# Selective scan: the scan's input multiply is issued on GpSimd instead of VectorE

## The chip, the cores and the metric

One core of one Trainium2 chip. The metric is the device time of one execution in microseconds (us). A core has five engines that run their own instruction streams and meet at semaphores: PE (TensorE, matmuls), DVE (VectorE), ACT (ScalarE), POOL (GpSimd) and SP (SyncE, which here only issues DMAs).

## What is computed

A decoder layer over 2048 tokens of 256 channels: a Mamba block with a feed-forward part, a cross-attention over 1601 context tokens with 16 heads, and a soft mixture of 8 experts. The change lies in the Mamba block's selective scan:

```
A = -jnp.exp(A_log)                       # 512 channels x 16 states
def step(h, inp):
    d_t, u_t, b_t, c_t = inp
    dA = jnp.exp(d_t[..., None] * A)
    h = dA * h + (d_t * u_t)[..., None] * b_t[:, None, :]
    y = jnp.einsum('bdn,bn->bd', h, c_t)
    return (h, y)
...
y = selective_scan(u, delta, A, Bm, Cm) + u * D
y = y * jax.nn.silu(z)
```

## The kernel before

Channels lie on the 128 partitions in four blocks (`DB` = 4), time runs along the free dimension. The 2048 tokens are cut into `NC` = 4 chunks of `C` = 512. For each chunk, for each half of the channel blocks (`p`, `DP` = 2 blocks of 128 channels), for each of the 16 states (`n`) there is one step `w`; `NU` = 32 steps in a chunk, 128 in all, and `i` is the step's number in its chunk. The work of a step:

- ACT, `decays` (L552): exp(delta x A) into a PSUM bank, one for each of the two blocks, two steps ahead at most.
- DVE, `scan_input` (L847): `dbu[w % DR] = du x B`, where `du` is delta x u, [128, 2, 512] in SBUF, and B is a row of 512 values that a DMA has copied to all partitions (`bg`), used for both blocks through a broadcast view (`over`). `DR` = 3 buffers.
- DVE, `scan` (L864): two `tensor_tensor_scan` of 128x512, h = decay x h + dbu, with the decay in PSUM and dbu in SBUF; between them `carry_over` (L854) of the step before, a copy of two last columns, which keeps the state for the next chunk.
- DVE, `times_c` (L874) of the step before: the state x C, in SBUF.
- PE, `add_states` (L1308): sums the states into two PSUM banks by matmuls with the identity. For every fourth pair of states (`SUMMED`) POOL adds the two states first (`add_pair`, L425).

An order written out by hand puts the rest of the block between the steps: on DVE, at fixed `i`, the softplus steps (L811, L816, L822, L829), `du` (L837), the convolution (L797, L801), norms (L768 to L785, L897, L913), residuals and the gate (`gated`, L882) of this chunk or its neighbours. POOL's loop has, beside the adds, the reciprocal roots of the norms (L419): `layer_norm_root` at i=2 (chunk 0) and i=18, `second_root` at i=5, `first_root` at i=15. SP loads B and C rows two states at a time into two buffers each; a B load waits for `dbu_ready`, a C load for `hc_ready`. In the steps, DVE's order is

```
scan(w)
if w + 1 < NW_ALL:
    scan_input(w + 1)
if w >= 1:
    times_c(w - 1)
...
```

followed by what the fixed positions add. Semaphores count: `scan_done` two a step, `dbu_ready` one a step. The attention and the experts come after the Mamba block.

Of the kernel before, what the change touches and what calls it, by code (L numbers as in the profile page):

```python
# [13 lines left out]
ALU = mybir.AluOpType  # L14
# [32 lines left out]
BG = 2  # L47
# [11 lines left out]
DR = 3  # L59
# [20 lines left out]
def decoder_layer(nc, x_d, ctx_d, win_d, xproj_d, dtw_d, wout_d, w1_d, w2_d, wq_d, wk_d, wv_d, wo_d,  # L80
                  chan_d, scales_d, rows_d, slots_d, mw1_d, mw2_d, mb2_d, out_d, bc_scratch):
    with ExitStack() as ctx:
# [323 lines left out]
        @block.gpsimd  # L406
        def _(pool):
            pool.memset(ident[:, :], 0.0).then_inc(S["consts"], 1)
            pool.memset(ones[:, :], 1.0).then_inc(S["consts"], 1)
            pool.memset(mhalf[:, :], -0.5).then_inc(S["consts"], 1)  # L410
            pool.memset(flat(carry), 0.0).then_inc(S["consts"], 1)
            pool.memset(upad[:, :, 0:TAPS - 1], 0.0).then_inc(S["consts"], 1)
            pool.wait_ge(S["consts"], 1)
            pool.affine_select(out=ident[:, :], in_=ident[:, :], compare_op=ALU.not_equal, fill=1.0, base=0,
                               pattern=[[-1, P]], channel_multiplier=1).then_inc(S["consts"], 1)

            def rsqrt(dst, src, n):

                return pool.tensor_tensor(dst[:, 0:n], src[:, 0:n], mhalf[:, 0:n], ALU.pow)  # L419

            pool.wait_ge(S["consts"], 6)
            def add_pair(j):

                pool.wait_ge(S["hc_ready"], 2 * j + 2)
                pool.tensor_tensor(state(2 * j), state(2 * j), state(2 * j + 1), ALU.add).then_inc(S["pair_ready"], 1)  # L425

            def layer_norm_root(c):
                pool.wait_ge(S["ve1"], c + 1)
                rsqrt(rstd, ve, CT).then_inc(S["rs1"], 1)

            def first_root(c):
                pool.wait_ge(S["ms1"], c + 1)
                rsqrt(rstd2, ve2, CT).then_inc(S["rms1"], 1)

            def second_root(c):
                pool.wait_ge(S["ms2"], c + 1)
                rsqrt(rstd3, ve3, CT).then_inc(S["rms2"], 1)

            layer_norm_root(0)
            for c in range(NC):  # L440
                for i in range(NU):
                    w = c * NU + i
                    if w % 2 == 0 and w // 2 - 2 in SUMMED:
                        add_pair(w // 2 - 2)
                    if i == 2 and c == 0:
                        layer_norm_root(1)
                    if i == 5 and c >= 2:
                        second_root(c - 2)
                    if i == 15 and c >= 1:
                        first_root(c - 1)  # L450
                    if i == 18 and c + 2 < NC:
                        layer_norm_root(c + 2)
            second_root(NC - 2)
            first_root(NC - 1)
            pool.wait_ge(S["yz_ready"], NC * DP)
            pool.memset(vx, 0.0).then_inc(S["vx_init"], 1)
            pool.wait_ge(S["vx_init"], 1)
            pool.memset(vx[:, :, :, HD:HD + 1], 1.0).then_inc(S["vx_init"], 1)
            second_root(NC - 1)
            pool.wait_ge(S["rms2"], NC)  # L460
            pool.sem_inc(S["mamba_done"], 1)


            pool.wait_ge(S["ve3"], 1)
            rsqrt(rstd, ve, TT).then_inc(S["rs3"], 1)
            pool.wait_ge(S["rs3"], 1)
            pool.wait_ge(S["mamba_done"], ENGINES)
            pool.wait_ge(S["vx_init"], 2)
            pool.memset(kx[XR:XR + 1, :, :], 1.0).then_inc(S["vx_init"], 1)
            pool.wait_ge(S["vx_init"], 3)  # L470
            pool.memset(half[:, :], 0.5).then_inc(S["consts"], 1)
            pool.wait_ge(S["consts"], 7)
            pool.wait_ge(S["kx_in"], 16 * DK * len(TERMS))
            pool.wait_ge(S["kn_ps"], 1)
            pool.memset(arena[XR:XR + 1, qx_at:qx_at + NH * T // 2], 0.0).then_inc(S["vx_init"], 1)
            pool.wait_ge(S["vx_init"], 4)
            pool.wait_ge(S["bound_step"], 7)
            pool.tensor_tensor(bound[:, 1:2], bound[:, 0:1], half[:, :], ALU.pow).then_inc(S["root_ready"], 1)
            pool.wait_ge(S["root_ready"], 1)
            pool.wait_ge(S["ms4"], 1)  # L480
            rsqrt(rstd2, ve2, NE).then_inc(S["rms4"], 1)

            for n, (t0, t1) in enumerate(EARLY_LATE):
                pool.wait_ge(S["ve5"], n + 1)
                rsqrt(rstd[:, t0:t1], ve[:, t0:t1], t1 - t0).then_inc(S["rs5"], 1)
                pool.wait_ge(S["ms5"], n + 1)
                rsqrt(rstd2[:, t0:t1], ve2[:, t0:t1], t1 - t0).then_inc(S["rms5"], 1)
# [264 lines left out]
        def _(dve):  # L752
# [84 lines left out]
                dve.tensor_tensor(flat(du[:, DP * p:DP * p + DP]), flat(delta[:, DP * p:DP * p + DP]),  # L837
                                  flat(channels_of(c, p)), ALU.mult).then_inc(S["du_ready"], 1)

            def scan_input(w):  # L840

                c, p, n = step(w)
                if n == 0:
                    dve.wait_ge(S["du_ready"], c * DP + p + 1)
                if n % BG == 0:
                    dve.wait_ge(b_in[w // BG % 2], 16 * (w // BG // 2 + 1))
                dve.tensor_tensor(dbu[:, w % DR], du[:, DP * p:DP * p + DP], over(bg[:, w // BG % 2, n % BG], DP),  # L847
                                   ALU.mult).then_inc(S["dbu_ready"], 1)

            def carry_over(w):  # L850

                c, p, n = step(w)
# [77 lines left out]
            step_size(0, 0)  # L930
            step_channels(0, 0)
            dve.wait_ge(S["w_mamba"], 16 * 6)
            scan_input(0)
            for c in range(NC):
                more = c + 1 < NC
                for i in range(NU):
                    w = c * NU + i
                    scan(w)
                    if w + 1 < NW_ALL:
                        scan_input(w + 1)  # L940
                    if w >= 1:
                        times_c(w - 1)
                    if c == 0:
                        if i == 1:
                            norm_stats(1)
                        if i == 2:
                            norm_moments(1)
                            norm_variance(1)
                        if i == 4:
                            normed_input(1)  # L950
                    if i == 2 and c >= 2:
                        second_residual(c - 2)
                    if i == 3 and c:
                        gated(c - 1, 1)
                    if i == 4 and c >= 2:
                        second_mean(c - 2)
                    if i == 6:
                        step_rounded(c, 1)
                        if c >= 2:
                            second_norm(c - 2)  # L960
                    if i == 7:
                        step_rest(c, 1)
                        if c >= 2:
                            mamba_out(c - 2)
                    if i == 8:
                        step_sum(c, 1)
                        step_size(c, 1)
                    if i == 9:
                        step_channels(c, 1)
                    if i in (9, 10, 11, 12) and more:  # L970
                        convolution(c + 1, i - 9)
                    if i == 13 and more:
                        conv_keep(c + 1)
                    if i in (12, 13) and c:
                        first_residual(c - 1, i - 12)
                    if i == 14 and c:
                        first_mean(c - 1)
                    if c + 2 < NC:
                        if i == 15:
                            norm_stats(c + 2)  # L980
                        if i == 16:
                            norm_moments(c + 2)
                            norm_variance(c + 2)
                        if i == 20:
                            normed_input(c + 2)
                    if i == 17 and c:
                        first_norm(c - 1)
                    if i == 19:
                        gated(c, 0)
                    if more:  # L990
                        if i == 24:
                            step_rounded(c + 1, 0)
                        if i == 25:
                            step_rest(c + 1, 0)
                        if i == 26:
                            step_sum(c + 1, 0)
                        if i == 27:
                            step_size(c + 1, 0)
                        if i == 28:
                            step_channels(c + 1, 0)  # L1000
# [759 lines left out]
```

## Time and profile before

| | us |
|---|---|
| median of 3 runs | 1756.85 |
| lowest, highest | 1754.22, 1757.03 |
| profiled execution | 1756.85 |
| its span in the profile | 1754.8 |
| busy in the span: PE, DVE | 1365.7, 944.0 |
| busy in the span: ACT, POOL | 905.4, 103.0 |

The profile lists each engine's operations with start and duration. An operation that waits inside for something other than a semaphore is listed as busy; waits at a semaphore are idle time. DVE's next operation is listed from a little before the end of the last. A group "line engine op, out<-in" gives the count, the busy time, the mean of one, and the idle time before them with what ended it.

### The profile page before, as it was taken

The page shows a single profiled execution, that of the slowest core. Times are in us where ns is not written, and L with a number is a line of the kernel's source. Part 1 is how long each engine was busy: PE and PEld are TensorE (multiplying, and loading weights), DVE is VectorE, ACT ScalarE, POOL GpSimd, SP SyncE. Part 2 cuts the span into 40 slices and gives each one's busy share as a digit, 9 for nine tenths or more (in the row PEclk, how much of TensorE's full clock was granted, in tenths as well). Part 3 has the DMA queues.
Part 4 walks back from the last instruction along what each step waited for, and adds up shares of the span by engine and source line. Part 5 has one row for each costly group of instructions (what it writes and reads, how often), then busy time and mean ns, then how long its engine had stood idle before and what let it go on. Part 6 is the DMA issues. An engine that isn't in the chain of part 4 may idle for free.

```text
span 1754.8 us, 15133 instructions
## 1 busy us (share of the span) xinstructions
PE 1365.7 (78%) x5511; PEld 637.4 (36%) x5511; DVE 944.0 (54%) x1213; ACT 905.4 (52%) x1164; POOL 103.0 (6%) x49
## 2 busy tenths in 40 slices
PE   6466547578766865489963499999999997989999
PEld 2122113134322432245541122322323223558887
DVE  4999999999999999981371100100101005461001
ACT  4424423454435642251142499899898991761310
POOL 0000000000000000001143000000000001000000
PEclk9577778889877987799976599999999996989999
DMA  5322222223222222311089600000000000010801
GB/s 186 96 72 97 96 96 72 89 103 98 72 72 97 96 96 93 99 60 49 24 87 104 65 1 1 1 1 1 0 0 0 0 0 0 1 48 1 335 1 48
DMA packets 35630, 107.94 MB, mean 62 GB/s; under 512 B 3650, under 2 KB 14146, under 8 KB 32915
## 3 DMA queue, kind: packets, MB, share of 16 engines
q1 hardware_dynamic: 35572, 107.19, 22.4%
q8 instruction: 34, 0.56, 0.1%
q14 instruction: 24, 0.20, 0.0%
HBM read 93.60 MB, written 2.36 MB: 55 GB/s over the span
## 4 chain that ended last, share of the span: by engine, by line
PE 43%; DVE 31%; ACT 10%; issue 9%; DMA 4%; SPq 1%; POOL 1%; DVEq 0%; ACTq 0%; POOLq 0%
PE ps L1549 9%; PE ps L1534 9%; DVE arena L864 8%; DVE arena L847 7%; DVE arena L874 6%; ACT arena L691 6%; PE ps L1308 4%; PE ps L1658 3%; DMA arena<-arena 3%; PE ps L1699 3%; PE ps L1353 2%; PE ps L1687 2%; PE ps L1676 2%; PE ps L1344 1%; PE ps L1253 1%
## 5 line engine op out<-in xcount | busy, mean ns | idle before, releaser
L691 ACT ACTIVATE arena<-ps,bound 128x1024 f32<-128x1024 f32 (+1 forms) x416 | 421.1, 1215 | 26.7 <-PE ps L1534 26.7
L1308 PE MATMUL ps<-arena,ident 128*128 128x512 f32 x452 | 273.4, 749 | 187.7 <-DVE arena L874 103.0
L864 DVE TENSOR_TENSOR_SCAN arena<-ps,arena 128x512 f32<-128x512 f32 x256 | 322.3, 1272 | 10.8 <-ACT ps L552 10.7
L552 ACT ACTIVATE ps<-arena 128x512 f32<-128x512 f32 x256 | 171.4, 688 | 268.4 <-DVE arena L864 266.5
L1534 PE MATMUL ps<-arena 97*128 (+3 forms) x832 | 218.9, 385 | 23.2 <-issue 21.2
L1549 PE MATMUL ps<-arena 128*32 128x512 f32 (+1 forms) x1664 | 222.8, 608 | 1.1 <-ACT arena L691 0.9
L1308 PEld LDWEIGHTS ps<-arena,ident 128*128 128x128 f32 x452 | 99.7, 234 | 340.6 <-DVE arena L874 142.1
L1132 DVE COPY arena<-ps 128x512 f32<-128x512 f32 x16 | 11.1, 691 | 356.2 <-PE ps L1549 356.2
L874 DVE TENSOR_TENSOR arena<-arena 128x1024 f32<-128x1024 f32 x128 | 155.2, 1213 | 0.0
L847 DVE TENSOR_TENSOR arena<-arena 128x1024 f32<-128x1024 f32 x128 | 152.9, 1194 | 0.1
L1534 PEld LDWEIGHTS ps<-arena 97*128 97x128 bf16 (+1 forms) x832 | 67.5, 99 | 227.5 <-ACT arena L691 140.6
L1239 PE MATMUL ps<-ident,arena 128*128 128x128 f32 x392 | 58.6, 291 | 39.2 <-DVE arena L1042 13.7
L1297 PE MATMUL ps<-arena 128*128 128x512 f32 x32 | 29.2, 1065 | 72.6 <-DVE arena L882 72.6
L419 POOL TENSOR_TENSOR rstd<-ve,mhalf 128x4 f32<-128x4 f32 (+3 forms) x18 | 23.5, 1307 | 911.5 <-DVE ve L1157 470.3
L1239 PEld LDWEIGHTS ps<-ident,arena 128*128 128x128 f32 x392 | 45.2, 147 | 74.5 <-issue 58.0
L1253 PE MATMUL ps<-arena 128*128 128x512 f32 x128 | 64.1, 648 | 7.6 <-DVE arena L887 6.8
L1549 PEld LDWEIGHTS ps<-arena 128*32 128x32 f32 (+1 forms) x1664 | 32.9, 108 | 95.5 <-ACT arena L691 78.3
L1344 PE MATMUL ps<-arena 128*128 128x512 f32 x128 | 61.5, 629 | 0.7 <-ACT arena L563 0.7
L1353 PE MATMUL ps<-arena 128*128 128x256 f32 x256 | 59.1, 384 | 3.1 <-ACT arena L568 3.1
L1658 PE MATMUL ps<-arena 128*128 128x257 f32 x256 | 58.6, 393 | 2.5 <-ACT arena L737 2.5
L425 POOL TENSOR_TENSOR arena<-arena 128x1024 f32<-128x1024 f32 x15 | 36.7, 2446 | 399.6 <-DVE arena L874 399.6
L1623 PE MATMUL ps<-arena 128*128 128x512 f32 x128 | 59.6, 610 | 0.0
(178 smaller groups left out, 1441.8 us busy)
## 6 DMA issues: line engine op xcount, KB each, us to landing
arena<-bc_scratch SPq DMA_DIRECT2D x128, 512.0 KB, 4.3
arena<-in_mw SPq DMA_DIRECT2D x16, 1024.0 KB, 8.3
arena<-arena SPq DMA_DIRECT2D x48, 128.0 KB, 15.1
arena<-arena SPq DMA_DIRECT2D x12, 400.2 KB, 16.4
arena<-in_w SPq DMA_DIRECT2D x2, 1024.0 KB
out<-xt SPq DMA_DIRECT2D x4, 512.0 KB, 2.9
xt<-in_x SPq DMA_DIRECT2D x1, 1536.0 KB
arena<-in_ctx SPq DMA_DIRECT2D x1, 1200.8 KB, 7.6
```

Source lines behind the costliest of these rows:

```text
L552: act.activation(decay_bank(w, x), delta[:, d], ACT.Exp, scale=neg_a[:, d, n:n + 1]).then_inc(S["da_ready"], 1)
L691: act.activation(flat(prob[0:n, v % 2, 2 * h:2 * h + 2]), ps[0:n, 2 * (r % 3):2 * (r % 3) + 2, :].rearrange("p a b -> p (a b)"), ACT.Exp, ...
L847: dve.tensor_tensor(dbu[:, w % DR], du[:, DP * p:DP * p + DP], over(bg[:, w // BG % 2, n % BG], DP), ALU.mult).then_inc(S["dbu_ready"], 1)
L864: dve.tensor_tensor_scan(state(w)[:, x], decay_bank(w, x), dbu[:, w % DR, x], carry[:, d, n:n + 1], ALU.mult, ALU.add).then_inc(S["scan_do ...
L874: dve.tensor_tensor(state(w), state(w), over(cg[:, w // BG % 2, n % BG], DP), ALU.mult).then_inc(S["hc_ready"], 1)
L1239: return pe.transpose(dst, src, ident[:, :])
L1253: last = mm(dst, win[:, k, tok(o)], a0t[:, k], start=(k == 0), stop=(k == DK - 1))
L1308: last = mm(bank(x), ident[:, :], state(2 * j + s)[:, x], start=False, stop=(j % HP == HP - 1 and (j in SUMMED or s == 1)))
L1353: mm(acc, gate[:, f, tok(i)], w2[:, f], start=(f == 0), stop=False)
L1534: last = mm(ps[0:n, 2 * (r % 3) + x, :], kx[0:XR + 1, head, b * P:b * P + n], qx[0:XR + 1, head, c * C:c * C + C] if first else qx[0:XR + ...
L1549: last = mm(ps[2 * HD * x:2 * HD * x + 2 * HD, 6 + g % 2, :], vx[0:n, b, G * g + x, :], prob[0:n, v % 2, x], start=(b == 0), stop=(b == KB ...
L1658: last = mm(ps[:, 4 + x if x < 4 else x - 4, 0:DM + 1], lg[:, t, tok(x)], xn[:, t, :], start=(t == 0), stop=(t == TT - 1))
```

## The change

`scan_input` moves from DVE's stream to POOL's, in front of whatever POOL does at step `w`. DVE no longer issues it. On POOL it needs one wait that DVE had by its own order: that the scans of step w-3, which read the same one of the three `dbu` buffers, are done. Operands, values and buffers are the same.

```
--- before.py
+++ after.py
@@ -419,6 +419,18 @@
                 return pool.tensor_tensor(dst[:, 0:n], src[:, 0:n], mhalf[:, 0:n], ALU.pow)
 
             pool.wait_ge(S["consts"], 6)
+            def scan_input(w):
+
+                c, p, n = step(w)
+                if n == 0:
+                    pool.wait_ge(S["du_ready"], c * DP + p + 1)
+                if n % BG == 0:
+                    pool.wait_ge(b_in[w // BG % 2], 16 * (w // BG // 2 + 1))
+                if w >= DR:
+                    pool.wait_ge(S["scan_done"], DP * (w - DR + 1))
+                pool.tensor_tensor(dbu[:, w % DR], du[:, DP * p:DP * p + DP], over(bg[:, w // BG % 2, n % BG], DP),
+                                   ALU.mult).then_inc(S["dbu_ready"], 1)
+
             def add_pair(j):
 
                 pool.wait_ge(S["hc_ready"], 2 * j + 2)
@@ -440,6 +452,7 @@
             for c in range(NC):
                 for i in range(NU):
                     w = c * NU + i
+                    scan_input(w)
                     if w % 2 == 0 and w // 2 - 2 in SUMMED:
                         add_pair(w // 2 - 2)
                     if i == 2 and c == 0:
@@ -837,16 +850,6 @@
                 dve.tensor_tensor(flat(du[:, DP * p:DP * p + DP]), flat(delta[:, DP * p:DP * p + DP]),
                                   flat(channels_of(c, p)), ALU.mult).then_inc(S["du_ready"], 1)
 
-            def scan_input(w):
-
-                c, p, n = step(w)
-                if n == 0:
-                    dve.wait_ge(S["du_ready"], c * DP + p + 1)
-                if n % BG == 0:
-                    dve.wait_ge(b_in[w // BG % 2], 16 * (w // BG // 2 + 1))
-                dve.tensor_tensor(dbu[:, w % DR], du[:, DP * p:DP * p + DP], over(bg[:, w // BG % 2, n % BG], DP),
-                                   ALU.mult).then_inc(S["dbu_ready"], 1)
-
             def carry_over(w):
 
                 c, p, n = step(w)
@@ -930,14 +933,11 @@
             step_size(0, 0)
             step_channels(0, 0)
             dve.wait_ge(S["w_mamba"], 16 * 6)
-            scan_input(0)
             for c in range(NC):
                 more = c + 1 < NC
                 for i in range(NU):
                     w = c * NU + i
                     scan(w)
-                    if w + 1 < NW_ALL:
-                        scan_input(w + 1)
                     if w >= 1:
                         times_c(w - 1)
                     if c == 0:
```

## Rows read from the trace of the kernel before

**Rows 1.** The page: span, busy tenths in 40 slices of 43.9 us.
```profile
span 1754.8 us, 15133 instructions
PE   6466547578766865489963499999999997989999
DVE  4999999999999999981371100100101005461001
```

**Rows 2.** Windows: busy us (and count) of PE, PEld, DVE, ACT, POOL; clock.
```profile
42.00:750.00 708.00, 444.49 (x948) 197.46 (x949) 694.81 (x779) 298.18 (x439) 44.74 (x23) 0.79 0.27 89
```

**Rows 3.** Waits from 60 to 740 us: who, for whom, total, times, longest.
```profile
ACT ps L552 <- DVE arena L864: 249.5, 130, 5.7
```

**Rows 4.** Timeline, DVE, one plain step: start, duration, operation.
```profile
705.38 1.27 DVE L864 TENSOR_TENSOR_SCAN arena<-ps,arena 128x512 f32<-128x512 f32 x1
706.58 0.14 DVE L854 COPY arena<-arena 128x2 f32<-128x2 f32 x1
706.63 1.27 DVE L864 TENSOR_TENSOR_SCAN arena<-ps,arena 128x512 f32<-128x512 f32 x1
707.82 1.20 DVE L847 TENSOR_TENSOR arena<-arena 128x1024 f32<-128x1024 f32 x1
708.94 1.21 DVE L874 TENSOR_TENSOR arena<-arena 128x1024 f32<-128x1024 f32 x1
710.07 1.27 DVE L864 TENSOR_TENSOR_SCAN arena<-ps,arena 128x512 f32<-128x512 f32 x1
```

**Rows 5.** Groups from 60 to 740 us, and all of POOL's L425 (min/median/max).
```profile
L864 DVE TENSOR_TENSOR_SCAN arena<-ps,arena 128x512 f32<-128x512 f32 x232 | 292.2, 1272 | 10.7 <-ACT ps L552 10.7
...
L847 DVE TENSOR_TENSOR arena<-arena 128x1024 f32<-128x1024 f32 x117 | 139.7, 1194 | 0.0
...
L854 DVE COPY arena<-arena 128x2 f32<-128x2 f32 x116 | 32.3, 278 | 0.0
...
L425 POOL TENSOR_TENSOR arena<-arena x15: 2338/2345/2727, 82.8 to 741.1; 128x1024 f32<-128x1024 f32 x15
```

**Rows 6.** Timeline around the add at 137.97 us.
```profile
136.67 1.22 DVE L874 TENSOR_TENSOR arena<-arena 128x1024 f32<-128x1024 f32 x1
...
137.81 1.27 DVE L864 TENSOR_TENSOR_SCAN arena<-ps,arena 128x512 f32<-128x512 f32 x1
...
137.97 2.34 POOL L425 TENSOR_TENSOR arena<-arena 128x1024 f32<-128x1024 f32 x1 [52.45 <-DVE arena L874]
139.00 1.33 DVE L854 COPY arena<-arena 128x2 f32<-128x2 f32 x1
```

**Rows 7.** Timeline around the add at 324.91 us.
```profile
324.91 2.34 POOL L425 TENSOR_TENSOR arena<-arena 128x1024 f32<-128x1024 f32 x1
324.94 2.33 DVE L854 COPY arena<-arena 128x2 f32<-128x2 f32 x1
```

**Rows 8.** Timeline around the add at 457.92 us, and four undisturbed multiplies.
```profile
457.76 0.68 DVE L811 TENSOR_SCALAR arena<-arena 128x1024 f32<-128x1024 f32 x1
...
457.92 2.72 POOL L425 TENSOR_TENSOR arena<-arena 128x1024 f32<-128x1024 f32 x1 [11.82 <-DVE arena L874]
...
458.36 3.75 DVE L913 SCALAR_TENSOR_TENSOR arena<-arena,rstd,scales 128x256 f32<-128x256 f32 x4
...
714.76 1.66 DVE L897 SCALAR_TENSOR_TENSOR arena<-arena,rstd,scales 128x256 f32<-128x256 f32 x4
```

**Rows 9.** Timeline, DVE: convolution's operations, and `gated`.
```profile
302.71 0.54 DVE L797 TENSOR_SCALAR arena<-arena,chan 128x512 f32<-128x512 f32 x1
...
303.28 2.32 DVE L801 SCALAR_TENSOR_TENSOR arena<-arena,chan 128x512 f32<-128x512 f32 x3
...
725.72 1.22 DVE L882 TENSOR_TENSOR arena<-ps,arena 128x1024 f32<-128x1024 f32 x1
```

**Rows 10.** A variance and root (timeline), and the scratch loads (DMA issues).
```profile
62.75 1.01 POOL L419 TENSOR_TENSOR rstd<-ve,mhalf 128x4 f32<-128x4 f32 x1 [53.30 <-DVE ve L778]
...
arena<-bc_scratch SPq DMA_DIRECT2D x128, 512.0 KB, 4.3
```

More of the change, by code:

```diff
@@ L421, in _, with scan_input @@
             pool.wait_ge(S["consts"], 6)
+            def scan_input(w):
+                c, p, n = step(w)
+                if n == 0:
+                    pool.wait_ge(S["du_ready"], c * DP + p + 1)
+                if n % BG == 0:
+                    pool.wait_ge(b_in[w // BG % 2], 16 * (w // BG // 2 + 1))
+                if w >= DR:
+                    pool.wait_ge(S["scan_done"], DP * (w - DR + 1))
+                pool.tensor_tensor(dbu[:, w % DR], du[:, DP * p:DP * p + DP], over(bg[:, w // BG % 2, n % BG], DP),
+                                   ALU.mult).then_inc(S["dbu_ready"], 1)
             def add_pair(j):
@@ L442, in _ @@
                     w = c * NU + i
+                    scan_input(w)
                     if w % 2 == 0 and w // 2 - 2 in SUMMED:
@@ L838, in step_channels @@
                                   flat(channels_of(c, p)), ALU.mult).then_inc(S["du_ready"], 1)
[L840 to L848, printed above, removed]
             def carry_over(w):
@@ L932, in _ @@
             dve.wait_ge(S["w_mamba"], 16 * 6)
-            scan_input(0)
             for c in range(NC):
@@ L938, in _ @@
                     scan(w)
-                    if w + 1 < NW_ALL:
-                        scan_input(w + 1)
                     if w >= 1:
```

## The prediction

> **What bounds the kernel now.** I read the page's head and its 40 slices first [rows 1]: up to about slice 18 VectorE (DVE) reads 9 almost throughout, while TensorE (PE) reads 4 to 8. That is the Mamba stage, and the change lies wholly in it. Behind it PE reads mostly 9, and nothing is edited there. The windows [rows 2] say the same in numbers: in the 708 us from 42 to 750, DVE is busy 694.8 us, PE 444.5, ScalarE (ACT) 298.2, GpSimd (POOL) 44.7. The waits show who is late: ACT's decays wait 249.5 us for DVE's scans [rows 3], while the scans wait 10.7 us in all for the decays (the idle time in [rows 5]). So in this stage time is what DVE issues, one step of the scan (`w`) after the other.
>
> One plain step is in [rows 4]: scan 705.38, copy 706.58, scan 706.63, `scan_input` 707.82, `times_c` 708.94, next scan 710.07. Issue to issue: 1.20, 0.05, 1.19, 1.12, 1.13, together 4.69 us. Durations overlap by some 0.07 us, so I use the spacings.
>
> The decisive rows are the 15 existing big POOL operations, `add_pair` [rows 5]: median 2345 ns, for a 128x1024 add of two SBUF operands, where DVE takes 1.2 us. What happens on DVE beside one of them is in [rows 6]: the add runs 137.97 to 140.31; the scan issued at 137.81 takes its usual 1.27; the copy at 139.00, usually 0.14, takes 1.33 and ends with the add. In the worst case [rows 7] a copy issued 0.03 us after the add takes 2.33: they end at 327.27 and 327.25. So a scan (one operand in PSUM) runs beside a POOL operation, and the copy does not. The third case [rows 8] has DVE operations with two SBUF operands, and shows who goes first: `step_rounded` (L811, a fast operation, 0.68 us for 1024 columns) is issued at 457.76, POOL's add at 457.92 takes 2.72 instead of 2.34 (0.38 of it a wait for DVE), and then the four L913 multiplies, queued on DVE since 458.36, take 3.75. Four operations of the same kind and size take 1.66 elsewhere. So POOL, which waited, got in ahead of DVE's next instruction, and that was shut out for 3.75 - 1.66 = 2.09 us.
>
> The Trainium skill has this as a rule (SBUF — State Buffer, "Who interferes with whom"): a VectorE instruction with two SBUF inputs, or in a two-port mode, and a GpSimd instruction that reads SBUF exclude each other, for the whole instruction of whichever came first. By that rule the moved multiply is no free work beside DVE, and the trace agrees: 2.09 us of shut-out for a 2.34 us add.
>
> **The change, part by part.** Removed from DVE: 128 `scan_input`, 128 x 1.12 (spacing; the duration is 1194 ns, [rows 5]) = 143.4 us, all on the path. Added to POOL: 128 multiplies of the same shape, called G(w) below. The trace has no POOL multiply with a broadcast operand; the nearest row is the add, 2.34 us, and I take that. Bounds: 1.19 below (what DVE takes), 2.73 above (the add with its wait in it). 128 x 2.34 = 300 us, so POOL has room; what matters is whom each shuts out.
>
> When does G(w) come? It waits for both scans of w-3, so it is released at the end of step w-3's second scan. `times_c` is already issued by then (1.19 after the scan's issue, the scan takes 1.27), and a semaphore reaches POOL about 0.08 later (137.89 to 137.97, [rows 6]). So `times_c` goes first, G waits for it (its listed duration should be near 2.34 + 1.05 = 3.4), and takes over when it ends, as in [rows 8]. The price depends on what DVE has next. There are 125 such steps (w-3 = 0 to 124; `i` is the step in the chunk):
> - Next is a scan, then the copy: 73 steps. The copy would come 1.19 later, so the cost is 2.09 - 1.19 = 0.90; the copy in [rows 6] lost 1.19 (there POOL started slightly later). I take 1.0: 73.0. This includes i=6, where the add goes first and G behind it.
> - Next is an operation with two SBUF operands or a fast copy/scale: i=7, 8, 9 in four chunks, i=24 to 28 in three, i=17 in three, and two with small copies and scales (i=13 and 16): 32 steps at the whole 2.09 = 66.9.
> - Next is L797, one SBUF operand, 0.57 from its issue to that of L801, which has two [rows 9]: i=10, 11, 12 in three chunks, 9 x (2.09 - 0.57) = 13.7.
> - Next are 1.1 us or more with one operand in PSUM, or a single operand (`gated`, listed 1.22 [rows 9]; statistics, input norm, `second_residual`), and then a scan: 11 steps at 0, as 1.1 + 1.19 covers 2.09.
>
> Sum 153.6. Start: G(0) takes 2.34 where 1.12 was, which is 1.2 more, and G(2) shuts out the first copies for some 2.1: 3.3. At i=2 of chunk 0, POOL stops for `layer_norm_root(1)` ahead of G(3), and DVE issues the variance only at the end of that very step: 1.01 (root [rows 10]) + 2.34 and two hand-overs of 0.08 = 3.5, which is 2.5 above its price. The ten other roots in the loop make POOL wait for a DVE result one or two steps ahead of the multiply that is queued behind; with the ring of three that still comes in time, but two G then follow closely and the root's 1.01 may keep the port: 0 to 1.01 each, I take half, 5. The 15 adds stay. They now have a G right behind them on POOL's queue. If the copy gets in between, nothing is added; if not, the copy waits a further 1.19. No row shows it: 0 to 1.2, I take 0.5, 7.5.
>
> The b loads wait for `dbu_ready`, which POOL now gives earlier relative to DVE; its input is needed two steps ahead of the scan, and a load lands in 4.3 us [rows 10] with two buffers, some 9 us apart. I cost that at nothing; the cover is POOL's own lead. PE waits for pair sums, with six state buffers between; it had 708 - 444.5 = 264 us without work, so nothing there either. ACT's decays wait for scans as before.
>
> 153.6 + 3.3 + 2.5 + 5 + 7.5 = 171.9 added, 143.4 removed: +28.5. The profiled execution took 1756.85, which is the median itself: 1785.4. With the ends taken together (0.90 a plain step, no price for adds and roots: -20; 1.19, full adds and roots: +29), the forecast's own range is 1766 to 1815.
>
> **Rivals.**
> - *DVE keeps the port.* If DVE's queued instruction goes ahead of the waiting POOL, G moves to the next scan and the 32 + 9 steps cost 1.0 instead of 2.09 and 1.52: 35 + 5 less, 1746. For it: nothing; against it [rows 8]. It decides where the 41 steps average under 1.27 us instead of 1.97, 28.5 us less.
> - *No exclusion for this multiply.* Then the 143 us go, less 3 at the start: 1617, and PE, busy 444 of what would be 568 us, still has room. The copies of [rows 6, 7] speak against it.
> - *POOL gets in ahead of `times_c`.* The margin is about 0.15 us. If the multiply is granted first, `times_c` is shut out whole, with no scan to cover it: 125 x 2.09 = 261 in place of 153.6: 1893. Against it [rows 8]: the DVE operation with that same head start went first.
> - *The multiply is slower than the add.* Every 0.1 us is 12.5 us. At 2.34 + 0.47 (a fifth more) it is +59: 1844. That kinds differ on POOL is shown by the root, 1.01 us for four columns [rows 10]. The Trainium skill (GPSIMD Engine Reference, "4.1 Engine selection") puts add, mul and max together at about twice VectorE's time; by it the sum stays, and no run here has yet shown the multiply.
>
> **How the numbers follow.** Forecast 0.68, DVE keeps the port 0.10, no exclusion 0.04, POOL first 0.08, slow multiply 0.10. The time is the forecast's, 1785. The range 1745 to 1844 takes in the first rival and the slow multiply and leaves out the second and the third (1617 and 1893), 0.12 together, and a little of the tails. Runs of this kernel spread from 1754.2 to 1757.0, so 0.2% (3.5 us) is about what can be told. Faster: most of the first rival, all of the second, 0.13. Same: the rest of the first and the forecast's low tail, 0.07. Slower: 0.80.
>
> **What the new profile would show.** L854's copy (mean 278 ns, [rows 5]) near 1 us or more; L874's mean unchanged at about 1.21 us [rows 4] if DVE goes first there, near 3.3 us if POOL does; L816, L822, L829, L837 and L801's first with 2 us added; L864 unchanged at 1272; the POOL multiply listed at 3.3 to 3.5 us for waiting; a plain step at 4.5 to 4.8 instead of 4.69; DVE busy share as high as before, because a shut-out counts as busy. Behind the stage nothing moves. I would be wrong if the multiply's undisturbed time is not 2.3, if the order at a hand-over differs, or if DVE comes to stand still for `dbu_ready` in many steps instead of in one.

## The result, and the profile after

The changed kernel takes 1783.43 us in the median of 4 runs (1782.74 to 1787.45), beside 1755.53 before on the same chip: a ratio of 1.0164, 95% interval 1.0144 to 1.0183. It is 1.6% slower. The forecast was 1785, with its own range 1766 to 1815.

The page of the changed kernel: span, and the busy tenths of DVE and POOL in 40 slices. Its line numbers differ: L431 is the moved multiply, L437 the adds (before L425), L565 the decays (L552), L857 the copy (L854), L867 the scans (L864), L877 `times_c` (L874), L885 `gated` (L882); the lines from L768 to L837 are 13 higher.

```profile
span 1782.1 us, 15188 instructions
...
DVE  4899998999999999994082200100101005452001
...
POOL 0646564465635556660153000000000001000000
```

The stretch of the Mamba stage, which is 27 us longer; columns as in [rows 2]:

```profile
42.00:777.00 735.00, 453.21 (x942) 198.66 (x943) 714.90 (x656) 297.70 (x438) 415.17 (x146) 0.77 0.25 87
```

POOL went from 44.7 to 415.2 us of busy time, and DVE, from which 143 us of work were taken, from 694.8 to 714.9. DVE still sets the pace. The groups from 60 to 767 us (count, busy us, mean ns, idle before them) say where its time is now; [rows 5] has those from 60 to 740 us of the kernel before:

```profile
L431 POOL TENSOR_TENSOR arena<-arena 128x1024 f32<-128x1024 f32 x118 | 359.8, 3056 | 221.6 <-DVE arena L867 221.6
L867 DVE TENSOR_TENSOR_SCAN arena<-ps,arena 128x512 f32<-128x512 f32 x231 | 292.0, 1271 | 15.2 <-ACT ps L565 9.5 <-POOL arena L431 5.8
...
L877 DVE TENSOR_TENSOR arena<-arena 128x1024 f32<-128x1024 f32 x116 | 155.4, 1340 | 0.0
...
L857 DVE COPY arena<-arena 128x2 f32<-128x2 f32 x115 | 79.6, 692 | 0.0
...
L810 DVE TENSOR_SCALAR arena<-arena,chan 128x512 f32<-128x512 f32 x12 | 24.7, 2061 | 0.0
...
L850 DVE TENSOR_TENSOR arena<-arena 128x1024 f32<-128x1024 f32 x7 | 23.6, 3366 | 0.0
...
L885 DVE TENSOR_TENSOR arena<-ps,arena 128x1024 f32<-128x1024 f32 x7 | 8.5, 1209 | 0.0
```

The scans are as long as before. The copy's mean went from 278 to 692 ns, `times_c` from about 1.2 to 1.34 us, the convolution's first tap (L810) from 0.54 [rows 9] to 2.06 us, the product `du` (L850) from 1.2 to 3.37. `gated` (L885), with its operand in PSUM, kept 1.21 us. None of it is listed as idle time: an instruction that is shut out counts as busy.

A plain step (timeline: start, duration), to be read beside [rows 4, 6]:

```profile
749.78 1.19 DVE L877 TENSOR_TENSOR arena<-arena 128x1024 f32<-128x1024 f32 x1
...
749.93 3.24 POOL L431 TENSOR_TENSOR arena<-arena 128x1024 f32<-128x1024 f32 x1 [3.99 <-DVE arena L867]
750.89 1.27 DVE L867 TENSOR_TENSOR_SCAN arena<-ps,arena 128x512 f32<-128x512 f32 x1
...
752.09 1.11 DVE L857 COPY arena<-arena 128x2 f32<-128x2 f32 x1
...
753.11 1.27 DVE L867 TENSOR_TENSOR_SCAN arena<-ps,arena 128x512 f32<-128x512 f32 x1
...
754.30 1.19 DVE L877 TENSOR_TENSOR arena<-arena 128x1024 f32<-128x1024 f32 x1
```

The multiply is released while `times_c` runs, waits in its own listed 3.24 us (2.34 of work) until `times_c` is done, and runs beside the next scan; the copy behind that scan takes 1.11 us instead of 0.14. From one `times_c` to the next it is 4.52 us where it was 4.69 [rows 4]. In a step with softplus work, as at the step that computes `du`, nothing covers the multiply:

```profile
624.44 1.19 DVE L877 TENSOR_TENSOR arena<-arena 128x1024 f32<-128x1024 f32 x1
...
624.60 3.24 POOL L431 TENSOR_TENSOR arena<-arena 128x1024 f32<-128x1024 f32 x1 [3.60 <-DVE arena L867]
625.56 3.36 DVE L850 TENSOR_TENSOR arena<-arena 128x1024 f32<-128x1024 f32 x1
```

The 3.36 us of L850 are 2.15 more than its usual 1.21.

### The profile page after: what moved, and what is told of

The parts are those of the page before. It is cut to its first block, busy times and chain, and to the rows that moved or that the text cites. A ratio compares the mean times of both kernels' runs of the same rounds, so it can differ in the third digit from the quotient of the medians.

```text
span 1782.1 us, 15188 instructions
## 1 busy us (share of the span) xinstructions
PE 1375.9 (77%) x5511; PEld 639.2 (36%) x5511; DVE 963.8 (54%) x1085; ACT 904.8 (51%) x1164; POOL 490.5 (28%) x177
## 4 chain that ended last, share of the span: by engine, by line
PE 40%; DVE 33%; ACT 11%; issue 9%; DMA 4%; SPq 1%; POOL 1%; DVEq 0%; ACTq 0%; POOLq 0%
PE ps L1549 9%; PE ps L1534 9%; DVE arena L867 8%; DVE arena L877 8%; ACT arena L704 6%; DVE arena L857 3%; DMA arena<-arena 3%; PE ps L1658 3%; PE ps L1699 3%; PE ps L1308 2%; PE ps L1353 2%; PE ps L1676 2%; PE ps L1687 2%; PE ps L1239 1%; DVE arena L835 1%
## 5 line engine op out<-in xcount | busy, mean ns | idle before, releaser
L431 POOL TENSOR_TENSOR arena<-arena 128x1024 f32<-128x1024 f32 x128 | 388.5, 3042 | 265.3 <-DVE arena L867 228.2
L1308 PE MATMUL ps<-arena,ident 128*128 128x512 f32 x452 | 278.3, 759 | 204.9 <-DVE arena L877 120.4
L704 ACT ACTIVATE arena<-ps,bound 128x1024 f32<-128x1024 f32 (+1 forms) x416 | 420.8, 1213 | 27.3 <-PE ps L1534 27.3
L565 ACT ACTIVATE ps<-arena 128x512 f32<-128x512 f32 x256 | 172.1, 688 | 319.6 <-DVE arena L867 317.8
L867 DVE TENSOR_TENSOR_SCAN arena<-ps,arena 128x512 f32<-128x512 f32 x256 | 323.5, 1271 | 17.7 <-ACT ps L565 9.5
L877 DVE TENSOR_TENSOR arena<-arena 128x1024 f32<-128x1024 f32 x128 | 170.8, 1335 | 0.0
L1239 PE MATMUL ps<-ident,arena 128*128 128x128 f32 x392 | 60.5, 296 | 39.9 <-DVE arena L1042 13.7
L857 DVE COPY arena<-arena 128x2 f32<-128x2 f32 x128 | 89.3, 698 | 0.0
L1297 PE MATMUL ps<-arena 128*128 128x512 f32 x32 | 29.0, 1059 | 68.6 <-DVE arena L885 68.6
L1253 PE MATMUL ps<-arena 128*128 128x512 f32 x128 | 68.0, 681 | 7.3 <-DVE arena L890 6.5
L1344 PE MATMUL ps<-arena 128*128 128x512 f32 x128 | 63.5, 647 | 0.7 <-ACT arena L576 0.7
L1623 PE MATMUL ps<-arena 128*128 128x512 f32 x128 | 59.5, 609 | 0.0
```

The lines of the kernel that those rows point to most:

```text
L431: pool.tensor_tensor(dbu[:, w % DR], du[:, DP * p:DP * p + DP], over(bg[:, w // BG % 2, n % BG], DP), ALU.mult).then_inc(S["dbu_ready"], 1)
L565: act.activation(decay_bank(w, x), delta[:, d], ACT.Exp, scale=neg_a[:, d, n:n + 1]).then_inc(S["da_ready"], 1)
L704: act.activation(flat(prob[0:n, v % 2, 2 * h:2 * h + 2]), ps[0:n, 2 * (r % 3):2 * (r % 3) + 2, :].rearrange("p a b -> p (a b)"), ACT.Exp, ...
L857: dve.tensor_copy(carry[:, DP * p:DP * p + DP, n:n + 1], state(w)[:, :, C - 1:C]).then_inc(S["carry_done"], 1)
L867: dve.tensor_tensor_scan(state(w)[:, x], decay_bank(w, x), dbu[:, w % DR, x], carry[:, d, n:n + 1], ALU.mult, ALU.add).then_inc(S["scan_do ...
L877: dve.tensor_tensor(state(w), state(w), over(cg[:, w // BG % 2, n % BG], DP), ALU.mult).then_inc(S["hc_ready"], 1)
```

## Experiments

All are compared with the kernel before, run on the same chip (1755 to 1757 us).

**Both halves apart.** First, the multiply left out on both engines; the scans read `du` itself, so the product with B is missing from the output, and the waits that hung on it hang on `scan_done` or `du_ready`:

```
-    scan_input(w)
...
-    dve.tensor_tensor_scan(state(w)[:, x], decay_bank(w, x), dbu[:, w % DR, x],
+    dve.tensor_tensor_scan(state(w)[:, x], decay_bank(w, x), du[:, d],
```

> The multiply by B is left out on both engines: the scans read du itself, so its values are not the layer's. My theory: the saving from taking it off VectorE is real and complete, and all that the change lost came back as shut-outs: about 1755.5 - 143 = 1612 us, a plain step of 3.57 us, copies at 0.14 us. The rival, that another engine bounds the stage once VectorE is relieved, expects 1640 us or more, with VectorE idle for ScalarE's decays or for sums of states.

Measured: 1635.74 us (ratio 0.9316, 0.9286 to 0.9346), 120 less than before and 24 above the 1612 expected. The last scan is issued at 651.7 instead of 780.9 us, 129 earlier; of the 143 expected some 13 went into more waiting for the decays (23.7 us against 10.8). The attention's first exponential comes 117 us earlier (879.5 against 996.3), so 12 more were lost behind the stage, where VectorE's waits for the feed-forward part of the last chunks on TensorE grow from 55.1 to 68.4 us. So 120 of the 143 us are real in this order of DVE's instructions; the rest goes, as the rival has it, to waits for other engines.

Second, the multiply on DVE kept, and the same product computed once more on POOL into a spare buffer (stored as bfloat16) that nothing reads:

```
+    if w >= 3:
+        pool.wait_ge(S["scan_done"], DP * (w - 2))
...
+    pool.tensor_tensor(spare, du[:, DP * p:DP * p + DP], over(bg[:, w // BG % 2, n % BG], DP),
+                       ALU.mult).then_inc(S["loose_ready"], 1)
```

> VectorE keeps its multiply and GpSimd computes the same product into a spare buffer that nothing reads (stored as bfloat16), released when both scans of w-3 are done: the addition alone. If the price of a GpSimd multiply were one amount wherever it lands, the loss would be the 171 us of the change: 1927 us. By my theory the price hangs on what VectorE has next: now its own multiply runs at the release, GpSimd takes over behind it, and times_c, which has two SBUF operands, is shut out whole in nearly every step: 125 x 2.09 = 261 us, with the starts 265 to 275: about 2020 us; times_c near 3.2 us in the mean, the copies back at 0.14.

Measured: 1992.13 us (ratio 1.1346, 1.1323 to 1.1369), 236 more than before. The halves don't add up to the change: -120 and +236 against +28. The price hangs on the neighbour. Here the timeline shows DVE's own multiply (L866), POOL's (L436), and `times_c` (L893):

```profile
709.10 1.19 DVE L866 TENSOR_TENSOR arena<-arena 128x1024 f32<-128x1024 f32 x1
709.26 3.25 POOL L436 TENSOR_TENSOR arena<-arena 128x1024 bf16<-128x1024 f32 x1 [4.73 <-DVE arena L883]
...
710.22 3.37 DVE L893 TENSOR_TENSOR arena<-arena 128x1024 f32<-128x1024 f32 x1
```

`times_c` has a median of 3357 ns here, and every softplus operation keeps 1.21 to 1.22 us, since POOL is done before they come. The mean of `times_c` is 2723, not the 3.2 us expected, since in some steps the multiply met a copy or DVE's own multiply instead; in all the expectation was 28 us too high. It was still nearer than the rival's 1927, one price wherever the multiply lands.

**Where the multiply lands.** One number altered in the changed kernel:

```
-    pool.wait_ge(S["scan_done"], DP * (w - DR + 1))
+    pool.wait_ge(S["scan_done"], DP * (w - DR + 1) + 1)
```

> The changed kernel with one number altered: the GpSimd multiply waits for the first of the two scans of step w-2 instead of for the second of w-3. By my theory the copy is already issued, the multiply runs beside the second scan (1.19 us) and shuts out times_c for about 1.0 to 1.1 us in every step, and what stands behind times_c (softplus, convolution, norms) runs undisturbed: 125 x 1.05 + 8 = 139 us of losses in place of 171: about 1751 us, 32 us under the changed kernel. If the loss does not depend on where the multiply lands, it stays at 1783.

Measured: 1758.46 us (ratio 1.0015, 1.0004 to 1.0026), 25 us under the changed kernel, where 32 were expected. The timeline: copy, scan, POOL's multiply, `times_c`:

```profile
621.01 0.14 DVE L857 COPY arena<-arena 128x2 f32<-128x2 f32 x1
621.06 1.27 DVE L867 TENSOR_TENSOR_SCAN arena<-ps,arena 128x512 f32<-128x512 f32 x1
...
621.16 2.35 POOL L431 TENSOR_TENSOR arena<-arena 128x1024 f32<-128x1024 f32 x1 [2.35 <-DVE arena L867]
...
622.25 2.34 DVE L877 TENSOR_TENSOR arena<-arena 128x1024 f32<-128x1024 f32 x1
```

The multiply takes 2.35 us here, as it doesn't have to wait; its median over all 128 is 2345 ns, the add's exactly [rows 5]. It overlaps the second scan, and `times_c` pays 1.1 us in nearly every step (mean 2267 ns), while L810 keeps 537 ns and L850 1212. The same 128 multiplies, moved by half a step, cost 25 us less.

**Who shuts out whom.** POOL fills the buffer instead of multiplying (the product with B is missing from the output):

```
-    pool.tensor_tensor(dbu[:, w % DR], du[:, DP * p:DP * p + DP], over(bg[:, w // BG % 2, n % BG], DP),
-                       ALU.mult).then_inc(S["dbu_ready"], 1)
+    pool.memset(dbu[:, w % DR], 0.01).then_inc(S["dbu_ready"], 1)
```

> The changed kernel with the GpSimd multiply replaced by a fill of the same 128x1024 buffer, which reads nothing (the product by B is left out). A fill should take about 0.87 us (6656 columns take 5.64). If every GpSimd operation shuts out these VectorE operations, the fill waits for times_c like the multiply (listed at 1.9 us), and the softplus operations behind it lose about 0.8 us each. If only a GpSimd operation that reads shuts out VectorE's two-operand ones, the fill starts beside times_c, is listed at 0.87 us, and times_c and softplus keep 1.21 us; copies and fast scalar operations could still lose.

Measured in a single run: 1634.43 us, about the same as with no multiply at all. The timeline shows `times_c`, the fill and the next softplus operation:

```profile
561.87 1.20 DVE L876 TENSOR_TENSOR arena<-arena 128x1024 f32<-128x1024 f32 x1
...
562.00 0.95 POOL L431 MEMSET arena<- 128x1024 f32 x1 [4.81 <-DVE arena L866]
562.98 1.21 DVE L834 TENSOR_TENSOR arena<-arena 128x1024 f32<-128x1024 f32 x1
```

The fill starts and ends beside a `times_c` that takes its usual 1.20 us. So a POOL operation that only writes does no harm to `times_c`, which reads two operands from SBUF; it is POOL's reading that collides with them. The fill ended before the softplus product began and before a scalar operation came, so of those it says nothing. A few copies met a fill, where a root had delayed it:

```profile
441.01 0.95 POOL L431 MEMSET arena<- 128x1024 f32 x1
441.06 0.93 DVE L856 COPY arena<-arena 128x2 f32<-128x2 f32 x1
441.11 1.28 DVE L866 TENSOR_TENSOR_SCAN arena<-ps,arena 128x512 f32<-128x512 f32 x1
```

The copy is listed until the fill ends (0.93 us instead of 0.14), but the scan behind it starts 0.05 us later as always, and so the fill costs DVE nothing. Behind a multiply the scan starts only when the copy is done (753.11, above). Only two fills in a row cost something: with both from 380.03 to 381.87, the scan issued at 380.13 is listed 1.76 us and the next `times_c` comes at 382.00, some 0.7 us late.

The convolution's first tap has one tensor operand and yet lost 2 us. Was it the weight and bias, which it reads from SBUF?

```
-    dve.tensor_scalar(out, upad[:, d, j:j + C], conv_w[:, d, j:j + 1],
-                      ch("conv_b")[:, d:d + 1], ALU.mult, ALU.add)
+    dve.tensor_scalar(out, upad[:, d, j:j + C], 0.5 if c == 3 else conv_w[:, d, j:j + 1],
+                      0.0 if c >= 2 else ch("conv_b")[:, d:d + 1], ALU.mult, ALU.add)
```

> The changed kernel with the convolution's first tap in three forms, to see what makes it lose 2.0 us though it has one tensor operand: chunks 0 and 1 as they are (weight and bias read from SBUF, one value a partition), chunk 2 with weight from SBUF and bias 0, chunk 3 with 0.5 and 0 as constants (so the convolution's values are not the layer's there). If the values read from SBUF make it contend, chunk 3's first taps keep 0.54 us or less beside the GpSimd multiply and chunk 1's take 2.6. If any such scalar operation contends, chunk 3's are 2 us longer too; they may also run faster, as the softplus one does with constants (0.68 us for 1024 columns).

Measured in a single run: 1784.65 us. With two constants, undisturbed (the first tap of chunk 3, behind `du`) and beside the multiply:

```profile
508.74 0.41 DVE L810 TENSOR_SCALAR arena<-arena 128x512 f32<-128x512 f32 x1
...
514.98 2.57 DVE L810 TENSOR_SCALAR arena<-arena 128x512 f32<-128x512 f32 x1
```

The constants make it faster (0.41 us instead of 0.48 to 0.54), and it is shut out like the others, 2.57 us in all three forms. What the scalar operation reads beside its tensor is not the cause. Why it contends, and the statistics (last section) or the scan, also with one SBUF tensor, do not, these runs leave open.

**Covering the multiply.** If the price is what POOL's 2.2 us are not covered by, two scans in a row (2.39 us) should cover them. The copy is moved behind both scans, and `times_c` comes a step later so that it needn't wait for it:

```
     for x in range(DP):
...
-        if x == 0 and w >= 1:
-            carry_over(w - 1)
+    if w >= 1:
+        carry_over(w - 1)
...
-    if w >= 1:
-        times_c(w - 1)
+    if w >= 2:
+        times_c(w - 2)
...
-    if w % 2 == 0 and w // 2 - 2 in SUMMED:
-        add_pair(w // 2 - 2)
+    if w % 2 == 0 and w // 2 - 3 in SUMMED:
+        add_pair(w // 2 - 3)
```

> The changed kernel with VectorE's order in a step changed from scan, copy, scan, times_c(w-1) to scan, scan, copy, times_c(w-2). By my theory the GpSimd multiply (about 2.2 us) is then hidden beside two scans (2.39 us), the copies fall from 0.70 us in the mean to about 0.15, and only the shut-outs of softplus, convolution and norms stay, 93 us: 1612 + 93 + 8 + some 10 for the adds = about 1723 us. A rival in which the multiply costs its turn wherever it stands expects no gain over 1783.

Measured: 1779.02 us (ratio 1.013, 1.0113 to 1.0147): 56 us over the expectation. The cover works, as this step shows (`times_c`, POOL's multiply, the two scans in one row, the copy at 0.14, 3.55 us to the next `times_c`):

```profile
633.09 1.22 DVE L877 TENSOR_TENSOR arena<-arena 128x1024 f32<-128x1024 f32 x1
...
633.26 3.25 POOL L431 TENSOR_TENSOR arena<-arena 128x1024 f32<-128x1024 f32 x1 [0.31 <-DVE arena L867]
634.22 2.45 DVE L867 TENSOR_TENSOR_SCAN arena<-ps,arena 128x512 f32<-128x512 f32 x2
...
636.59 0.14 DVE L857 COPY arena<-arena 128x2 f32<-128x2 f32 x1
```

but the gain was given back. The waits of the stretch from 60 to 760 us:

```profile
PE ps L1309 <- POOL arena L437: 135.9, 13, 17.6
...
DVE arena L867 <- ACT ps L565: 37.5, 15, 5.6
```

TensorE waits 135.9 us for POOL's pair sums (before, from 60 to 740 us: 79.3), in order, and its other work behind them comes late. ScalarE waits for that (for TensorE's L1254, before L1253, 86.9 us instead of 25.1), and the scans for ScalarE, 44.4 us over the whole stage instead of 10.8. Behind the stage 14 us more are lost: from the last scan to the attention's first exponential it is 229.6 us (1019.9 - 790.3) instead of 215.4.

Without that lateness: the copy made by ScalarE, `times_c` and the adds where they were.

```
+    act.wait_ge(S["scan_done"], DP * (w + 1))
+    act.activation(carry[:, DP * p:DP * p + DP, n:n + 1], state(w)[:, :, C - 1:C],
+                   ACT.Copy).then_inc(S["carry_done"], 1)
```

> The changed kernel with the carry copy of each step made by ScalarE instead of VectorE, so that two scans follow each other and times_c stays where it was. In the run that moved the copy behind both scans on VectorE and delayed times_c by a step, plain steps fell to about 3.55 us, but the time only to 1779: TensorE then waited in order for GpSimd's pair sums, and ScalarE for TensorE. If that lateness, which the delayed times_c and adds brought, was the cause, this run shows the gain: 1636 (no multiply at all) + 93 (softplus, convolution and norms still shut out) + 8 at the start + some 15 for the adds = about 1750 us. If the hidden multiply does not help for another reason, it stays at 1775 or more.

Measured: 1759.02 us (ratio 1.0023, 1.0004 to 1.0041), 20 under the run above and 9 over the expectation. Softplus and convolution are shut out as before (the product `du` takes 3098 ns in the mean), and one wait is new: `times_c` waits 52.0 us for ScalarE's copies, in 19 places.

Then all of it: `times_c` last in its step, the multiply released by it, the roots moved.

```
+    if w >= DR + 1:
+        pool.wait_ge(S["hc_ready"], w - DR)
...
-    if w >= 1:
-        times_c(w - 1)
...
     step_channels(c + 1, 0)
+    if w >= 1:
+        times_c(w - 1)
```

> As the run with the copy on ScalarE, and with times_c put last in its step, behind softplus, convolution and norms, the GpSimd multiply released by times_c, and the roots taken one or two positions later in GpSimd's order. The multiply then always has two scans (2.39 us) beside it. By my theory nearly all shut-outs go: 1636 + 8 + 15 adds at 1.1 = about 1660 us, under both kernels. The rival, that GpSimd's multiply costs VectorE its time wherever it lands, or that lateness of other engines takes it back, expects 1720 or more.

Measured: 1648.87 us (ratio 0.9390, 0.9368 to 0.9412), faster than before by 6.1% and 11 us under the expectation. POOL's multiply now lies beside the two scans, and the product behind them (L862) loses 0.08 us:

```profile
577.76 1.22 DVE L881 TENSOR_TENSOR arena<-arena 128x1024 f32<-128x1024 f32 x1
578.89 2.45 DVE L873 TENSOR_TENSOR_SCAN arena<-ps,arena 128x512 f32<-128x512 f32 x2
...
579.12 2.35 POOL L433 TENSOR_TENSOR arena<-arena 128x1024 f32<-128x1024 f32 x1 [3.69 <-DVE arena L881]
...
581.26 1.29 DVE L862 TENSOR_TENSOR arena<-arena 128x1024 f32<-128x1024 f32 x1
```

Of the shut-outs little is left: `times_c` has a mean of 1350 ns, 0.14 us too much, and the first tap is back at 525 ns. The fast softplus operation (L836) still takes 1633 ns in the mean instead of 683.

Is it the order alone? The kernel before, with its multiply on DVE and only this order:

```
-    if x == 0 and w >= 1:
-        carry_over(w - 1)
...
-    if w >= 1:
-        times_c(w - 1)
...
+    if w >= 1:
+        times_c(w - 1)
```

> The kernel before, with VectorE's multiply where it was, and only the order of the fast kernel: the carry copy on ScalarE, times_c last in its step. If the order were worth the gain by itself, it would come near 1650. By my theory it removes only 128 copies at 0.05 us of spacing (6 us) and the copies' shut-outs by the adds (some 15), and the gain comes from the covered multiply: 1735 to 1755 us, less what VectorE waits for ScalarE's copies.

Measured: 1739.07 us (ratio 0.9896, 0.9854 to 0.9938; four runs from 1727.8 to 1746.0), within the 1735 to 1755 expected. The order gives about 16 of the 108 us; the other 92 or so come with the multiply on POOL under its cover, the roots moved included.

Three variants of the fast kernel, for what is left: the 15 sums on TensorE (`SUMMED = []`), the copy on POOL ahead of each multiply, and both.

> The run with cover, and the 15 pair sums moved from GpSimd to TensorE. In the run with cover the multiply that follows an add on GpSimd's queue shut out times_c or its neighbours (17.5 us on times_c). If that is worth its time, 1649 - 17 = 1632 us; if TensorE, which gets 60 more matmuls of 0.76 us, is by now near the bound, no gain or a loss of up to 20 us.

Measured: 1641.32 us (0.9345, 0.9332 to 0.9359), 8 us gained where 17 were expected. The stage itself gains them: its last scan is issued 18.5 us earlier (654.9 against 673.4). But the attention's first exponential comes only 9.9 earlier (880.1 against 890.0), so half is lost behind the stage.

```
+    if w >= 3:
+        carry_over(w - 3)
     scan_input(w)
```

> The run with cover, and the carry copy on GpSimd in front of each multiply instead of on ScalarE. times_c waited 32.6 us for ScalarE's copies, behind its table loads. GpSimd is free of these, but its copy (some 0.15 us) goes in front of the multiply and pushes it out of the cover of the two scans by about as much: -33 + 128 x 0.1 to 0.15 = 1629 to 1635 us, if GpSimd's small copy is not dearer than that; at 0.5 us it is 1660 or more.

Measured: 1647.50 us (0.9377, 0.9363 to 0.9391), not the 1629 to 1635 expected: the waits for ScalarE's copies are gone, but the scans wait 13.4 us for the decays in their place, and `times_c` is busy for 12.3 us more (185.0 against 172.7). The last scan is issued 14.5 us earlier (658.9 against 673.4), about what was expected of the stage; the attention's first exponential comes 2.2 us earlier (887.8 against 890.0). So most of the missing gain is lost behind the stage; what holds it there was not tested.

> Both last steps together: carry copy on GpSimd, all pair sums on TensorE. Each alone gave 1641 (sums) and 1647.5 (copy) against 1649 with neither. If they add: about 1639 to 1640 us; if the adds were what delayed GpSimd's copies, 1630 to 1635; if TensorE is the bound by then, 1641 again.

Measured: 1625.94 us (0.9268, 0.9252 to 0.9283), the fastest of the study, 7.3% under the kernel before, and 10 us under the kernel with no multiply in the old order. It lies under all three expectations: without the adds `times_c` is busy for 162.8 us instead of the 185.0 with POOL's copies and adds. How fast the kernel before would be with the adds on TensorE and the copy on POOL was not measured, so the share of the multiply in the 7.3% is not known. A plain step (`times_c`, POOL's copy waiting for it, two scans, the multiply; the next DVE operation comes at 566.73):

```profile
563.15 1.29 DVE L881 TENSOR_TENSOR arena<-arena 128x1024 f32<-128x1024 f32 x1
...
563.30 1.19 POOL L440 COPY arena<-arena 128x2 f32<-128x2 f32 x1
...
564.36 2.44 DVE L873 TENSOR_TENSOR_SCAN arena<-ps,arena 128x512 f32<-128x512 f32 x2
564.61 2.35 POOL L433 TENSOR_TENSOR arena<-arena 128x1024 f32<-128x1024 f32 x1
```

## Why the prediction was right, and where it was off

The mechanism held: the moved multiply and DVE's operations with two SBUF operands exclude each other, and the price is what DVE has next. Of the rivals, *DVE keeps the port* is refuted by L850 above, *no exclusion* by the copies, *POOL gets in ahead of `times_c`* by its median of 1194 ns in the changed kernel, *the multiply is slower* by 2345 ns undisturbed. That the price depends on the neighbour, and isn't one amount for each multiply, is shown by the three places where it was put: behind `times_c` 1783, beside the second scan 1758, beside both scans 1649.

The sum can be checked by comparing DVE's lines in the two traces (after minus before, busy time in the Mamba stage):

| term | predicted | measured |
|---|---|---|
| scan and copy next, adds, roots, the second start | 73.0 + 7.5 + 5 + 2.1 = 87.6 | copies 54.2, `times_c` 15.6: 69.8 |
| two operands or fast scalar next | 66.9 | softplus and `du` 55.9, norms 10.3, history copy 2.1: 68.3 |
| convolution next | 13.7 | 18.3 |
| one operand or PSUM next | 0 | 6.1 |
| G(0), the stall at i=2 | 1.2 + 2.5 = 3.7 | idle 6.9, scans 1.2: 8.1 |
| sum | 171.9 | 170.6 |
| removed, 128 x 1.12 | 143.4 | not read from these lines |

With the 143.4 as forecast, 170.6 - 143.4 = 27.2, and the span grew by 27.3. The run without the multiply supports the 143.4: its last scan came 129.2 us earlier after 12.9 us more of waiting, 142.1 together. That the total is so close is partly luck: four terms were too low, by 16.5 us together, and one too high, by 17.8.

- The step that failed is the class of one-operand operations. I let the first tap (L797) and the input norm (L785) run beside the multiply. Both are shut out whole: nine taps at 2.03 (18.3 instead of 13.7), and three norms at 2.03 (6.1 instead of 0). I had read "one SBUF operand" as the condition; the trace of before had shown only a scan beside POOL. The input norm at 74.83 takes 3.41 us where four operations took 1.38:

```profile
64.72 1.28 DVE L867 TENSOR_TENSOR_SCAN arena<-ps,arena 128x512 f32<-128x512 f32 x1 [3.43 <-POOL arena L431]
...
74.83 3.41 DVE L798 TENSOR_SCALAR arena<-xt,mv,rstd 128x256 f32<-128x256 f32 x4
```

- The plain steps were too many. A lengthened copy loses 1.11 - 0.14 = 0.97 us, near the 1.0 taken. But I counted 73 steps with a scan next (those at i=6 among them), and the trace has a scan right behind `times_c` in 55 places; 48 of their copies take 1.1 to 1.3 us, which costs 48 us.
- The roots cost more than the 5 us taken. A root stands ahead of a multiply on POOL and waits for DVE's mean or moments, so the multiply starts about as the copy is issued, and the copy waits for its whole length. Seven copies take 2.3 us in this way, 1.2 more than a plain one, 8 together. The rows below show one: root (726.92), multiply (727.91), copy (727.95).
- The adds cost nothing extra, where 7.5 was taken: lengthened copies lost 17.2 us to them before, and `times_c` loses 15.6 now, as POOL's queue lets the waiting copy in. Here a multiply (727.91) and an add (730.21) follow each other on POOL. The copy, issued at 727.95, gets in between, the scan starts at 730.19, and the add's price falls on `times_c`:

```profile
726.92 1.02 POOL L419 TENSOR_TENSOR rstd<-ve,mhalf 128x4 f32<-128x4 f32 x1 [6.64 <-DVE ve L895]
727.91 2.34 POOL L431 TENSOR_TENSOR arena<-arena 128x1024 f32<-128x1024 f32 x1
727.95 2.33 DVE L857 COPY arena<-arena 128x2 f32<-128x2 f32 x1
...
730.19 1.27 DVE L867 TENSOR_TENSOR_SCAN arena<-ps,arena 128x512 f32<-128x512 f32 x1
730.21 2.34 POOL L437 TENSOR_TENSOR arena<-arena 128x1024 f32<-128x1024 f32 x1
731.38 2.25 DVE L877 TENSOR_TENSOR arena<-arena 128x1024 f32<-128x1024 f32 x1
```

- The Trainium skill's rule (SBUF — State Buffer, "Who interferes with whom") that two-operand VectorE instructions contend with a GpSimd instruction that reads SBUF, and not with one that only writes it, agrees with the fill at 562.00 beside `times_c`. The same section counts `tensor_scalar` among the operations that can take the shared pair, in its two-port mode. By that, the first tap had to be watched as well, which the prediction left out; here it was shut out for 2.03 us, though in its form with weight and bias it took 0.54 us for 512 columns, against 0.68 for 1024 in the fast one [rows 8, 9].
- The stall at i=2 came as forecast: the scan at 64.72 stood idle for 3.43 us (above), where 3.5 was worked out. The start was dearer, 2.5 us of idle time where 1.2 was taken. That 1.2 was a slip in the sum: the 143.4 take away the first `scan_input` as well, so the whole 2.34 of G(0) had to be added.
- The costs of nothing that I gave to the b loads and to TensorE held: the scans waited 8.3 us for the multiply itself, in three places (the start, i=2 and one more of 2.3 us between 500 and 700), and 9.5 us for the decays in the stage (before: 10.8).

## What to carry to other kernels

Work moved from VectorE to GpSimd is not parallel by itself: in this kernel, while GpSimd read SBUF, VectorE's instructions with two SBUF operands, its `tensor_scalar` operations and its copies stood still, and the profile listed that as busy; so price such a move by what VectorE does during the 2.3 us, not by GpSimd's share of the span, and then arrange it: scans and operations with a PSUM operand put together to the length of the GpSimd operation, which is released as they begin. The same 128 multiplies made this kernel 1.6% slower or, so arranged, 6.1% faster; with the carry copy on GpSimd and the 15 adds on TensorE as well it was 7.3%. And look behind the stage: of the 18.5 and 14.5 us that the two single variants gained inside it, 9.9 and 2.2 reached the attention.

## What the runs showed of the hardware

- A GpSimd fill of 128x1024 (0.95 us) ran beside `times_c`, with two operands in SBUF, at no cost to either; a multiply of 2.34 us kept such work out for 2.1. A copy that meets a fill is listed until the fill's end (0.93 us), but the scan behind it is not held up.
- `tensor_scalar` is shut out also with one tensor operand and two constants (2.57 instead of 0.41 us), but `batch_norm_stats`, also with one SBUF tensor, is not. In the changed kernel two multiplies stand in one POOL row (150.53 to 156.16); the second waits for `times_c`, then the four statistics run beside it in 1.39 us; one of them takes 408 ns in the mean in both kernels:

```profile
150.53 5.63 POOL L431 TENSOR_TENSOR arena<-arena 128x1024 f32<-128x1024 f32 x2
...
151.70 2.25 DVE L877 TENSOR_TENSOR arena<-arena 128x1024 f32<-128x1024 f32 x1
...
153.88 1.39 DVE L781 BATCH_NORM_STATS2 stat<-xt 128x6 f32<-128x256 f32 x4
```

- Two GpSimd instructions in a row do not keep VectorE out: the waiting copy got in between (727.95 to 730.28).
- A two-column copy on GpSimd takes 0.18 us alone and 1.18 to 1.19 behind a `times_c` (563.30), so a small GpSimd operation, too, waits until `times_c` is done.
